# Where in a tile TensorE runs the last three convolution pieces and the next raw filters

## What was changed

The second piece of the half rows moves from position 7 to position 6, so that position 6 has two such pieces and position 7 one. In tiles that are `alone` (all of ddf 0, the first three of ddf 1) the raw filters of the tile three ahead are made at position 8 and no longer at position 7. The work itself is the same.

```diff
@@ -1097,7 +1097,7 @@
                 whole = [(odd, v) for odd in range(2) for v in range(3)] + [("half rows", v) for v in range(3)]
-                by_tap = {2: whole[0:2], 3: whole[2:3], 4: whole[3:5], 5: whole[5:6], 6: whole[6:7], 7: whole[7:9]}
+                by_tap = {2: whole[0:2], 3: whole[2:3], 4: whole[3:5], 5: whole[5:6], 6: whole[6:8], 7: whole[8:9]}
@@ -1120,7 +1120,7 @@
                         if pos == 7 and second:
                             take_middle(n + 2)
-                        if pos == 7 and third:
+                        if pos == (8 if alone(ddf, i) else 7) and third:
                             to_ddf, to = third
```

## The computation

```python
def _ddf_mul(x, cf, sf):
    ...
    for t in range(K * K):
        u, v = (t // K, t % K)
        patch = xp[:, :, u:u + H, v:v + W]
        out = out + patch * cf[:, :, t, None, None] * sf[:, t:t + 1, :, :]
    return out
...
out = _ddfpack(x, Ws, bs, W1, b1, W2, b2, std_ch)
out = jnp.where(out >= 0, out, NEG_SLOPE * out)
out = jax.lax.conv_general_dilated(out, Wc, window_strides=(1, 1), padding='SAME', ...)
return x + out + bc                      # then two more ddf layers, and a residual
```

## Where the time went without the edit

| | before |
|---|---|
| median of 3 runs | 13482.86 us |
| profiled execution's own time | 13501.46 us |
| its span | 13499.6 us |
| VectorE (DVE) busy | 11987.0 us, 89% |
| GpSimd (POOL) busy | 11821.4 us, 88% |
| TensorE (PE) matmul busy | 11680.8 us, 87% |
| ScalarE (ACT) busy | 4518.4 us, 33% |
| granted TensorE clock, mean | 0.926 |
| POOL's adds, L497: idle before them | 1640.1 us, of it for DVE's L819 864.0 us |
| DVE's products of ddf 0 and 1, L907: idle before them | 577.6 us, of it for PE's spreads 520.8 us |

### Its profile

One profiled execution on the slowest core, in us unless ns is written; L12 is line 12 of the kernel. 1 busy time (PEld: TensorE's weight loads), 2 busy tenths in 40 slices (PEclk: granted clock), 3 DMA queues, 4 the chain that ended last, 5 costly groups with the idle time before them and its releaser, 6 DMA issues.

```text
span 13499.6 us, 241887 instructions
## 1 busy us (share of the span) xinstructions
PE 11680.8 (87%) x63291; PEld 4178.3 (31%) x63291; DVE 11987.0 (89%) x14542; ACT 4518.4 (33%) x12561; POOL 11821.4 (88%) x6584
## 2 busy tenths in 40 slices
PE   6888988889888898888988889898898988989888
PEld 2332323323233232332323323233232333323333
DVE  7889888898998988889888898888989889898998
ACT  2332423324233242333423334233342333323333
POOL 6888988889888898888988889888898988989889
PEclk9999989999898998999989999899998999989999
DMA  3241422414224142242422324223242232422322
GB/s 70 62 108 51 112 54 64 107 51 112 55 67 103 51 113 52 67 103 53 114 51 72 99 53 115 50 74 95 54 113 50 79 92 54 114 49 81 91 55 86
DMA packets 1188988, 1044.35 MB, mean 77 GB/s; under 512 B 345026, under 2 KB 1088834, under 8 KB 1187522
## 3 DMA queue, kind: packets, MB, share of 16 engines
q1 hardware_dynamic: 1187522, 1027.43, 29.3%
HBM read 401.05 MB, written 471.86 MB: 65 GB/s over the span
## 4 chain that ended last, share of the span: by engine, by line
issue 46%; PE 28%; POOL 14%; DVE 10%; POOLq 2%; ACT 1%; DVEq 1%; SPq 0%; DMA 0%; ACTq 0%
POOL prod L497 13%; PE acc L1003 9%; PE acc L1076 9%; PE spread L1027 6%; DVE prod L907 3%; DVE img_a L844 2%; PE p_chain L977 1%; DVE spread L907 1%; DVE acc L907 1%; POOLq L492 1%; DVE prod L819 1%; PE p_norm L992 1%; PE p_chain L983 1%; PE acc L1044 1%; DVEq L894 0%
## 5 line engine op out<-in xcount | busy, mean ns | idle before, releaser
L497 POOL TENSOR_TENSOR prod<-prod 128x768 f32<-128x768 f32 x6192 | 11452.4, 1852 | 1640.1 <-DVE prod L819 864.0
L907 DVE SCALAR_TENSOR_TENSOR prod<-img_a,cf,spread 128x768 f32<-128x768 f32 x5600 | 5457.8, 1009 | 577.6 <-PE spread L1027 520.8
L1027 PE MATMUL spread<-filters,wcopy 54*128 54x384 bf16 x20736 | 3568.1, 348 | 1152.4 <-DVE prod L907 753.6
L1003 PE MATMUL acc<-prod,ident 128*128 128x384 f32 x8640 | 4075.4, 556 | 186.0 <-POOL prod L478 114.0
L907 DVE SCALAR_TENSOR_TENSOR prod<-img_b,cf,spread 128x768 f32<-128x768 f32 x3072 | 3010.5, 1009 | 527.2 <-PE spread L1027 479.2
L1076 PE MATMUL acc<-img_b,wconv 128*64 128x384 f32 (+1 forms) x19200 | 3057.1, 523 | 326.6 <-DVE img_a L844 317.5
L1027 PEld LDWEIGHTS spread<-filters,wcopy 54*128 54x128 bf16 x20736 | 975.8, 93 | 5953.1 <-DVE prod L907 3029.4
L1003 PEld LDWEIGHTS acc<-prod,ident 128*128 128x128 f32 x8640 | 1333.2, 194 | 1006.9 <-issue 698.6
L537 ACT ACTIVATE parts<-p_norm 128x192 bf16<-128x192 f32 x1152 | 381.3, 331 | 3153.3 <-PE p_norm L987 3152.9
L1076 PEld LDWEIGHTS acc<-img_b,wconv 128*64 128x64 f32 (+1 forms) x19200 | 921.5, 142 | 1287.8 <-issue 1226.3
L532 ACT ACTIVATE parts<-p_norm 128x192 bf16<-128x192 f32 x1152 | 381.6, 331 | 2609.5 <-DVE p_norm L735 2607.8
(11 more groups left out here) (94 smaller groups left out, 5819.4 us busy)
## 6 DMA issues: line engine op xcount, KB each, us to landing
parts_dram<-parts SPq DMA_DIRECT2D x1152, 144.0 KB, 1.9
img_b<-result SPq DMA_DIRECT2D x1536, 96.0 KB, 2.2
y_dram<-img_a SPq DMA_DIRECT2D x384, 384.0 KB, 2.6
kept<-y_dram SPq DMA_DIRECT2D x384, 384.0 KB, 3.2
result_dram<-result SPq DMA_DIRECT2D x768, 192.0 KB, 2.7
img_a<-in_x SPq DMA_DIRECT2D x330, 384.0 KB, 5.3
filters<-parts_dram SPq DMA_DIRECT2D x2304, 40.5 KB
img_a<-in_x SPq DMA_DIRECT2D x30, 432.0 KB, 5.3
```

What stands on the lines that cost most here:

```text
L497: nc.gpsimd.tensor_tensor(out=total, in0=total, in1=prod[:, (SLOTS_0 if own else SLOTS)[tap], :], op=ALU.add).then_inc(sum_step, 1)
L907: nc.vector.scalar_tensor_tensor(out=dst, in0=patch, scalar=cf[:, min(ddf, 1), tap:tap + 1], in1=psum_rows(spread[buf]), op0=ALU.mult, op1 ...
L1003: return nc.tensor.matmul(psum_rows(acc, 2 * chunk, 2), lhsT=ident[:], rhs=flat(prod[:, slot, chunk * CHUNK:(chunk + 1) * CHUNK]), start=F ...
L1027: mm = nc.tensor.matmul(psum_rows(spread[(par + pos) % 2], 2 * chunk, 2), lhsT=wcopy[c, tap, :], rhs=flat(filters[c, par, :]), start=True, ...
```

## Timing with the edit

Run time stayed within half a per cent, down by 0.16%.

The changed kernel took 13450.96 us (median of 18 runs), the kernel before 13475.69 us on the same chips (18 runs): ratio 0.9984, 95% interval 0.9977 to 0.999. That is 25 us, 0.16%, where 173 us were forecast, and it is outside the forecast range. The profiled execution took 13448.04 us, its span is 13446.2 us.

A forecast was written before the change was run, and what follows sets the result against it. The prediction took VectorE to set the pace in convolution tiles, waiting for the spread of position 8. 384 tiles times 0.45 us gave 173 us, 13482.9 - 173 = 13310 us; it predicted 13312 us, range 13235 to 13400.

The forecast's parts named there:

- VectorE sets the pace and waits for the spread of position 8: Convolution tiles: VectorE's one large wait is for a spread, at product 8, 15.1 us in 20 waits, 0.75 us each.
- The moves take 0.45 us a tile off VectorE's path: Product 8 starts at 2068.36 instead of 2068.82, 0.46 us off; about 0.44 in the tile with the smaller gap.
- A new gap of 0.1 us at position 7: Product 7 could start at 2067.09, where VectorE comes free at about 2066.98: a new gap of 0.1.
- VectorE's convolution store covers the later squares and variance: Raw filters delay squares and variance by over half a microsecond, but VectorE's convolution store covers the next spreads.
- The sum, 384 tiles times 0.45 us: 24 x 16 = 384 convolution tiles times 0.45 us give 173 us off the kernel's 13482.9 us.
- strongest case for a slower kernel: Raw filters hold position 8's followers; lower clock doubles position 6's 1.52 us; 0.1 us more per tile, 13520 us; chance 0.05.

## Review

### Why the prediction was wrong

**Main cause.** The change freed VectorE's path about as forecast where TensorE kept its upper clock, and TensorE's lower clock took most of it back. In 300 convolution tiles (tiles 4 to 23 of ddf 0 in images 2 to 16), 284 had over half a microsecond at 1.2 GHz in the changed kernel, 179 before. In the changed kernel a tile with such a low stretch took 13.68 us, one without 12.88 us. At one and the same share of low tiles the change is worth 0.35 us a tile (13.23 to 12.88 without, 14.01 to 13.68 with), by estimate 134 us in 384 tiles; the share rose from 0.60 to 0.95, and 0.35 times 0.80 us in 384 tiles is 107 us back. That the low clock is what took it was shown by giving TensorE two useless matmuls in its idle time at the start of these tiles: the low stretches left all 300 tiles in both kernels, the one before went to 13339.69 us and the changed one to 13193.48 us, 146 us apart.

The 27 us that this estimate leaves are near the 25 us measured, and that is in part luck. In the profiled executions all 384 convolution tiles together took only 10.6 us less (5302.1 to 5291.5 us), the other tiles of ddf 0 and 1 took 18 us more, and the gain between the two profiles lies in ddf 2, which the change does not touch.

**How the low stretches took it.** In the changed kernel the falls to the lower clock follow one another at the distance of a tile: 262 of the 269 times between two falls in the 300 tiles are 13.65 us. Before, 97 of 164 were 27.31 us and 62 were 13.65 us, a fall in every second tile or in every tile. In the fifth image of the changed kernel the tiles lengthened from 13.45 to 13.65 us and stayed there. With the raw filters moved alone 262 of 265 times are 13.65 us, and with two convolution pieces left out of the kernel before 270 of 285. So the tiles settle at the distance of the falls, and a schedule that frees more of the path gets little of it while they do. That the falls set the length of the tiles, and not the other way round, is a reading of these rows; no run tests it.

**VectorE sets the pace and waits for the spread of position 8.** Right. VectorE's wait for the spread of position 8 was 0.73 us a tile over the 300 tiles and is 0.24 us after.

**The moves take 0.45 us a tile off VectorE's path.** Right in size where the clock does not fall: with the two useless matmuls in both kernels the tiles took 13.23 us before and 12.77 after, 0.46 us less. But the reason was half wrong. The prediction said that 0.64 us of convolution work moves from position 7 to position 6. TensorE works in order and had nothing to wait for at position 7, so that piece delays the spread of position 8 from either place; with that piece moved alone the convolution tiles without a low stretch took 13.23 us, as before. The whole gain on the path comes from the raw filters, which went behind the spread; with them moved alone these tiles took 12.82 us, 12.88 with both moves. The times of the launches cannot tell this: the ratio to before was 0.9988 with the filters moved alone and 0.9972 with the piece moved alone, and the latter gain lay in ddf 2.

**A new gap of 0.1 us at position 7.** Right: VectorE waited 0.13 us on average for the spread of position 7, the price of a move that brought nothing to that path.

**VectorE's convolution store covers the later squares and variance.** Right in the convolution tiles: behind the moved filters VectorE had no new wait for the spreads of positions 0 and 1. The forecast left out the other tiles: the first three of ddf 0 took 6 us more in all (633.3 to 639.4 us for 45 tiles) and tiles 3 to 23 of ddf 1 11 us more (3145.1 to 3155.8 for 315), and with the useless matmuls in both kernels both rose by much the same, 7.5 and 11.8 us.

**The sum, 384 tiles times 0.45 us.** The forecast took 0.45 us off each of 384 convolution tiles, 173 us. This is the step that failed. It took the rows of before, with their mix of tiles at either clock, as if the mix stayed; of the 148 us that are missing the larger share of low tiles accounts for 107 by the estimate above, and 0.35 instead of 0.45 us a tile for another 38. The trace of before held the warning: two neighbouring tiles, with gaps of 0.88 and 0.56 us ahead of product 8, differ by the clock; with no low stretch in any tile that wait was 0.57 us on average. Behind a slow group of convolution pieces at position 2 (2.83 us) product 3 waited up to 0.39 us and TensorE stayed late to the tile's end. The prediction's strongest case for a slower kernel named the low clock, but at position 6 and as a doubling of work already there, not as more low stretches at position 2.

**Load or idleness.** A first theory on the clock, that a fuller TensorE brings the low stretches, fell: with two convolution pieces left out, 1.3 us less work a tile, they came in all 300 tiles of the kernel before. Two more matmuls at the start of the tile removed them. This agrees with the Trainium skill, "TensorE: Matmul & The Clock Gate", section "What's actually happening", by which the throttled state is the default and activity releases it. The Trainium skill, "TensorE: Matmul & The Clock Gate", section "A second HAM failure mode: psum-queue depth-cycling", tells of a kernel in which frequent short idle times between groups of matmuls make the clock swing between its two levels; this trace agrees, since the idle times ahead of the slow groups are 0.93 us at most in the stretches shown. But the idle time alone does not order the kernels: TensorE idled 2.16 us a tile before and 1.43 us in the changed kernel, where the low stretches are the more frequent, and 1.32 and 0.82 us with the two matmuls added.

**What stays open.** Why the falls come at a distance of 13.65 us, and why the raw filters at position 8 let the tiles fall into step with them, was not isolated. Nor was which of the two added matmuls is needed. Nor is it known why ddf 2, with the same code, spent less time at the low clock in the profile of the changed kernel (its tiles took 3758.2 us against 3810.6), which is most of the 53 us between the two profiled spans.

### What to carry to other kernels

Before multiplying a saved wait by a count of tiles, sort the tiles by the granted clock in the trace of before and ask whether the change alters how many fall to the low level; a pace-setting engine that waits for TensorE feels each. Where TensorE idles in pieces at a fixed place of a loop, matmuls with an unused result in that idle time can be worth more than the reordering: here two of them gave 1% alone, 2% with the change. On an engine that works in program order, only work that goes behind the awaited instruction shortens the wait; moving it between two places ahead of it does nothing. A difference of 0.2% in a launch can come from tiles that the change does not touch, so compare the touched ones.

### What the runs showed of the hardware

TensorE's granted clock fell to its lower level in the midst of a kernel that kept it 87% busy, with no idle time over 0.93 us ahead of the slow groups shown. What it did before the falls shown was thin: single spreads, one variance matmul and idle time of 0.2 to 0.9 us in between, at the start of the tile. In the changed kernel 181 of the 284 falls came 2.3 us after the start of the tile's first product, which is where the first convolution pieces start, and most of the falls were 13.65 us apart. Removing work moved and lengthened the low stretches (mean clock of the launch 0.926 to 0.909, and 0.913 to 0.886), adding about a microsecond of matmuls a tile raised it to 0.953 and 0.955 (from the kernel before and from the changed one). The launch grew shorter by 1.0% with more work and by 2.0% with more work and the change. With two pieces left out of the changed kernel, VectorE's 0.95 us leaky ReLU lasted about 2.41 us when it started 0.22 us after the start of one of GpSimd's adds (1.82 us), and ended 0.8 us after that add; started 1.69 us after the start of one, it lasted 0.95 us and the next add 2.42 us.
